# A second buffer for h, uneven last pieces, and another order of copies, projection and transposes for the first three groups of a fused block

## What was changed

`hT` becomes two buffers (the second lies where the unused `pj` lay), which the groups take in turn, and the copy of group n waits for the projection of group n - 2. The four last pieces of softplus cover 2, 4, 5 and 5 groups (8, 16, 20 and 20 pixels) instead of 4 each; the waits of `turn_h` follow them. VectorE's copy of group 0 stands behind the first of these pieces instead of the second. ScalarE's copy of group 2 stands ahead of the logarithm of group 0 instead of behind its root. TensorE projects group 0 ahead of the transposes of group 1 instead of behind them. The path of the projection through ScalarE and GpSimd (`proj_copy`, `pj`), which took no group, is taken out.

```diff
--- before.py
+++ after.py
@@ -143,10 +143,8 @@
         OD = 3
         outs = wk[:, 6 * RC:(6 + OD) * RC].rearrange("p (s r c) -> p s r c", s=OD, r=R)
         ysum = wk[:, 10 * RC:11 * RC].rearrange("p (r c) -> p r c", r=R)
-        hT = sb("hT", [128, R, C], f32)[:, :, :]
+        hT = [sb("hT", [128, R, C], f32)[:, :, :], rw[:, 0:RC].rearrange("p (r c) -> p r c", r=R)]
         acc = outs
-
-        pj = rw[:, 0:2 * RC].rearrange("p (s r c) -> p s r c", s=2, r=R)
 
 
         XLOADS = 8
@@ -299,7 +297,6 @@
         hT_fixed = sem("hT_fixed")
         wout_done = sem("wout_done")
         x1_ready = sem("x1_ready")
-        proj_out = sem("proj_out")
         st2 = sem("st2")
         ag2 = sem("ag2")
         log2 = sem("log2")
@@ -349,7 +346,8 @@
         CORNER_STEPS = [q for q in range(Q) if q * R // BH > BW - 1 - KS]
         PREP_ALL, PREP_EXPERTS = 12, 5
         CORNER_GATE, CORNER_DECAY = 8, 13
-        H_PIECES = 4
+        H_GROUPS = (0, 2, 6, 11, Q)
+        H_PIECES = len(H_GROUPS) - 1
 
         SETUP_STEPS = 7
         QB = 4
@@ -403,7 +401,7 @@
         def last_pieces(slots_of, k):
 
             first = (CHUNKS - BATCH) % VD
-            px = slice(k * NPX // H_PIECES, (k + 1) * NPX // H_PIECES)
+            px = slice(H_GROUPS[k] * R, H_GROUPS[k + 1] * R)
             return slots_of[:, first:first + BATCH].rearrange("p s (c n) -> p (s c) n", c=CH)[:, :, px]
 
         def last_v(k):
@@ -416,13 +414,12 @@
 
         QUARTERS = 4
         TURN_H, H_COPY, FIX, PROJECT, RESIDUAL, STAT_A, STAT_B, MOMENTS = 109, 102, 97, 92, 90, 80, 79, 76
-        PROJ_COPY = 90
         LOG_VAR, ROOT, MINUS, MEAN_ROOT, NORM_A, NORM_B, TURN_X, X_HIGH, X_LOW = 75, 72, 74, 70, 65, 62, 52, 51, 42
         ROUTER, ROUTE, LARGEST, GAP, PLACES, GAP_EXP, ONE_HOT = 33, 34, 30, 27, 24, 24, 20
         SHARE_SUM, SHARE_A, SPREAD, SPREAD_SUM = 21, 20, 17, 16
         BASE_MM, START_SUM = 3, 3
         SUM_PAIRS, SUM_TILE, FINAL = -8, -12, -23
-        VECTOR_STEPS = Q
+        EARLY_COPY = 2
         FILLERS, GAP_FILLERS, COLD_GROUPS = 22, 4, 3
         TURNS = range(-TURN_H, (Q + 2) * R * QUARTERS)
 
@@ -654,7 +651,7 @@
 
                 if n in CORNER_STEPS:
                     g.wait_ge(hT_ready, n + 1)
-                    g.tensor_tensor(hT[:, :, 0], hT[:, :, 0], fac[:, n * R // BH, n * R % BH:n * R % BH + R],
+                    g.tensor_tensor(hT[n % 2][:, :, 0], hT[n % 2][:, :, 0], fac[:, n * R // BH, n * R % BH:n * R % BH + R],
                                     ALU.mult).then_inc(hT_fixed, 1)
 
             def first_share(n):
@@ -678,12 +675,6 @@
                 wait_from_one(g, act_part, (n - TD + 1) * R)
                 g.tensor_tensor(wsel[:, n % TD], wt1[:, :, :],
                                 w1[:, :].unsqueeze(2).broadcast_to([128, R, E]), ALU.mult).then_inc(w_ready, 1)
-
-            def residual(n):
-                if n >= VECTOR_STEPS:
-                    g.wait_ge(proj_out, n - VECTOR_STEPS + 1)
-                    g.wait_ge(x2_in[n // LSTEPS], 16)
-                    g.tensor_tensor(x1[:, n], pj[:, n % 2], xin[:, n], ALU.add).then_inc(x1_ready, 1)
 
             def sum_pairs(n, r):
 
@@ -737,7 +728,7 @@
             g.wait_ge(h_ready, (BATCHES - 1) * BATCH)
             g.memset(xc[:, :, :, C - 1:C], 1.0).then_inc(ones_ready, 1)
 
-            pieces = ((minus_mean, MINUS), (mean_root, MEAN_ROOT), (share_gap, GAP), (share_sum, SHARE_SUM), (first_share, SHARE_A), (residual, RESIDUAL), (fix_corner, FIX), (spread, SPREAD), (spread_sum, SPREAD_SUM),
+            pieces = ((minus_mean, MINUS), (mean_root, MEAN_ROOT), (share_gap, GAP), (share_sum, SHARE_SUM), (first_share, SHARE_A), (fix_corner, FIX), (spread, SPREAD), (spread_sum, SPREAD_SUM),
                       (final, FINAL))
             for u in TURNS:
                 for n, r in due_tile(u, SUM_PAIRS):
@@ -875,20 +866,15 @@
                 last_exp(k)
                 last_log(k)
 
+            def copy_h(n):
+                a.wait_ge(t1_done, n + 1)
+
+                wait_from_one(a, wout_done, n - 1)
+                a.activation(hT[n % 2], PT, ACT.Identity, bias=eps_h[:, 0:1]).then_inc(hT_ready, 1)
+
             def h_copy(n):
-                if n == 0:
-                    return
-                a.wait_ge(t1_done, n + 1)
-
-                wait_from_one(a, wout_done, n)
-                a.activation(hT, PT, ACT.Identity, bias=eps_h[:, 0:1]).then_inc(hT_ready, 1)
-
-            def proj_copy(n):
-                if n >= VECTOR_STEPS:
-                    a.wait_ge(wout_done, n + 1)
-
-                    wait_from_one(a, x1_ready, n - 1)
-                    a.activation(pj[:, n % 2], PW, ACT.Copy).then_inc(proj_out, 1)
+                if n not in (0, EARLY_COPY):
+                    copy_h(n)
 
             def x_high(n):
                 a.wait_ge(t2_done, n + 1)
@@ -909,6 +895,8 @@
                     ins.then_inc(act_part, 1)
 
             def log_var(n):
+                if n == 0:
+                    copy_h(EARLY_COPY)
                 a.wait_ge(ag2, n + 1)
                 a.activation(lnv[:, n % 2, 0:R], mv[:, n % MD, 0:R, 1], ACT.Ln, bias=eps2[:, 0:1]).then_inc(log2, 1)
 
@@ -936,8 +924,7 @@
                 a.activation(eg2[:, :], gap[:, :], ACT.Exp).then_inc(e_ready, 1)
 
             pieces = ((h_copy, H_COPY), (log_var, LOG_VAR), (root, ROOT), (first_norm, NORM_A), (second_norm, NORM_B),
-                      (x_high, X_HIGH), (gap_exp, GAP_EXP),
-                      (proj_copy, PROJ_COPY))
+                      (x_high, X_HIGH), (gap_exp, GAP_EXP))
             for u in TURNS:
                 for e in range(AV):
                     for n, r in due_tile(u, -e):
@@ -1182,7 +1169,7 @@
             def last_softplus(k):
 
                 v.wait_ge(logp, (CHUNKS - BATCH) // PAIR + k + 1)
-                px, first = slice(k * NPX // H_PIECES, (k + 1) * NPX // H_PIECES), (CHUNKS - BATCH) * CH
+                px, first = slice(H_GROUPS[k] * R, H_GROUPS[k + 1] * R), (CHUNKS - BATCH) * CH
                 v.scalar_tensor_tensor(out=hs[:, first:C, px], in0=last_v(k), scalar=0.0,
                                        in1=last_l(k), op0=ALU.max, op1=ALU.add).then_inc(h_ready, 1)
 
@@ -1200,18 +1187,17 @@
                         softplus(k)
             def first_h_copy():
                 v.wait_ge(t1_done, 1)
-                v.tensor_scalar(hT, PT, EPS_SCAN, None, ALU.add).then_inc(hT_ready, 1)
+                v.tensor_scalar(hT[0], PT, EPS_SCAN, None, ALU.add).then_inc(hT_ready, 1)
 
             for k in range(H_PIECES):
                 last_softplus(k)
-                if k == 1:
+                if k == 0:
                     first_h_copy()
 
             def residual(n):
-                if n < VECTOR_STEPS:
-                    v.wait_ge(wout_done, n + 1)
-                    v.wait_ge(x2_in[n // LSTEPS], 16)
-                    v.tensor_tensor(x1[:, n], PW, xin[:, n], ALU.add).then_inc(x1_ready, 1)
+                v.wait_ge(wout_done, n + 1)
+                v.wait_ge(x2_in[n // LSTEPS], 16)
+                v.tensor_tensor(x1[:, n], PW, xin[:, n], ALU.add).then_inc(x1_ready, 1)
 
             def stat(n, r0, r1):
                 if r0 == 0:
@@ -1388,28 +1374,21 @@
                         spread_maxima(1)
 
             def turn_h(n):
-                p.wait_ge(h_ready, CHUNKS - BATCH + 1 + n * H_PIECES // Q)
+                p.wait_ge(h_ready, CHUNKS - BATCH + sum(1 for first in H_GROUPS if first <= n))
                 wait_from_one(p, hT_ready, n)
                 for r in range(R):
                     ins = p.transpose(PT[:, r], hs[:, :, n * R + r], identf[:, :])
                 ins.then_inc(t1_done, 1)
 
-            def projection_read(steps):
-
-                if steps > VECTOR_STEPS:
-                    p.wait_ge(proj_out, steps - VECTOR_STEPS)
-                else:
-                    wait_from_one(p, x1_ready, steps)
-
             def project(n):
                 p.wait_ge(hT_ready, n + 1)
                 wait_from_one(p, hT_fixed, sum(1 for q in CORNER_STEPS if q <= n))
 
-                projection_read(n)
+                wait_from_one(p, x1_ready, n)
                 wait_from_one(p, acc_init, issued(n, PROJECT, BASE_MM))
                 p.matmul(PW, ones3[:, :], brow[:, :].unsqueeze(1).broadcast_to([128, R, C]), start=True, stop=False)
                 for r in range(R):
-                    ins = p.matmul(PW[:, r], hT[:, r], wf[:, :], start=False, stop=r == R - 1)
+                    ins = p.matmul(PW[:, r], hT[n % 2][:, r], wf[:, :], start=False, stop=r == R - 1)
                 ins.then_inc(wout_done, 1)
 
             def turn_x(n):
@@ -1434,7 +1413,7 @@
             def base(n):
                 p.wait_ge(xTl_ready, n + 1)
 
-                projection_read(issued(n, BASE_MM, PROJECT))
+                wait_from_one(p, x1_ready, issued(n, BASE_MM, PROJECT))
                 wait_from_one(p, acc_init, n)
                 for r in range(R):
```

(5 more changed lines are left out.)

## What the kernel has to compute

```python
gate_A = sigmoid(conv7x7(ln(x), gA)); gate_B = sigmoid(conv7x7(ln(x), gB))
a = A_kernel_spatial * gate_A                 # not zero in one 7x7 corner of an image alone
b = conv7x7(ln(x), B) * gate_B
# 8 steps of h = c*h + v in log space, with the same c and v at each step:
log_z, log_coeffs = -softplus(-a), -softplus(a)
log_values = log_z + log(softplus(b) + 1e-6)
h = exp(scan(log_coeffs, log_values)[-1])
x1 = x + h @ W_out + b_out
t  = layernorm(x1)                            # per token, 128 channels
p, i = top_k(softmax(t @ router_w + router_b), 2); p = p / sum(p)
y  = x1 + sum_k p_k * (t @ expert_w[i_k] + expert_b[i_k])
```

## The kernel as it stood

| | us |
|---|---|
| time, median of 3 runs | 263.71 (263.27 to 266.45) |
| the profiled execution's own time | 262.83 |
| its span, slowest core (core 4) | 261.3 |
| spans of the 8 cores | 259.7 to 261.3 |
| PE / DVE / ACT / POOL busy in the span | 209.1 / 216.8 / 202.2 / 187.7 |
| end of the convolution stage, last softplus of `hs` | 115.3 |
| first matmul of the experts | 134.3 |
| TensorE's mean granted clock, by core | 0.971 to 0.987 |

### Its profile

One profiled execution on the slowest core, in us unless ns is written; L12 is line 12 of the kernel. 1 busy time (PEld: TensorE's weight loads), 2 busy tenths in 40 slices (PEclk: granted clock), 3 DMA queues, 4 the chain that ended last, 5 costly groups with the idle time before them and its releaser, 6 DMA issues.

```text
span 261.3 us, 8142 instructions; the slowest of 8 cores (259.7 to 261.3 us)
## 1 busy us (share of the span) xinstructions
PE 209.1 (80%) x1962; PEld 144.7 (55%) x1962; DVE 216.8 (83%) x853; ACT 202.2 (77%) x543; POOL 187.7 (72%) x397
## 2 busy tenths in 40 slices
PE   0005737597999999999789999999999998888780
PEld 0002212246999999667667667766667555444340
DVE  2688999978775765876789999999999999898865
ACT  2199979874267979657978899989999989866562
POOL 8933111416999964602356999999999999999994
PEclk9999997979999999999999999999999999999997
DMA  6936611188566763596000101111101111101112
GB/s 164 279 105 175 170 24 27 25 177 212 157 180 195 199 184 104 143 289 214 1 4 1 43 3 40 46 44 41 39 6 41 43 43 44 41 3 41 43 43 80
DMA packets 16642, 24.27 MB, mean 93 GB/s; under 512 B 7318, under 2 KB 8020, under 8 KB 16595
## 3 DMA queue, kind: packets, MB, share of 16 engines
q1 hardware_dynamic: 16595, 23.74, 32.1%
HBM read 19.01 MB, written 4.72 MB: 91 GB/s over the span
## 4 chain that ended last, share of the span: by engine, by line
PE 32%; DVE 31%; issue 19%; ACT 6%; DMA 5%; SPq 4%; DVEq 2%; ACTq 0%; POOL 0%; POOLq 0%
DVE work L1279 9%; PE PS L1380 6%; PE PS L1458 5%; DVE stats L1056 4%; PE PS L1460 4%; PE PS L1459 4%; DMA hs<-xb 3%; SPq L474 3%; PE PS L1412 2%; DVE mi L1259 2%; DMA toep<-tap_table 2%; DVE stats L1220 2%; PE PS L1347 2%; DVE XN L1237 2%; PE PS L1394 1%
## 5 line engine op out<-in xcount | busy, mean ns | idle before, releaser
L906 ACT ACTIVATE work<-PS,wsel 128x128 f32<-128x128 f32 x256 | 78.1, 385 | 16.0 <-PE PS L1460 10.8
L1279 DVE SCALAR_TENSOR_TENSOR work<-PS,wsel,work 128x128 f32<-128x128 f32 x192 | 64.0, 341 | 9.4 <-PE PS L1460 2.4
L1458 PE MATMUL PS<-weh,XN 128*128 128x384 f16 (+1 forms) x128 | 44.9, 351 | 7.9 <-DVE work L1279 6.1
L1380 PE MATMUL PS<-toep,XN 128*128 128x112 f16 x768 | 43.8, 220 | 1.8 <-DVE XN L1105 1.4
L1460 PE MATMUL PS<-weh,XN 128*128 128x384 f16 (+1 forms) x128 | 45.0, 352 | 0.0
L1459 PE MATMUL PS<-wel,XN 128*128 128x384 f16 (+1 forms) x128 | 45.0, 351 | 0.0
L1380 PEld LDWEIGHTS PS<-toep,XN 128*128 128x128 f16 x768 | 43.3, 98 | 2.1 <-issue 2.1
L692 POOL TENSOR_TENSOR work<-work 128x512 f32<-128x512 f32 x31 | 39.4, 1270 | 0.6 <-ACT work L906 0.6
L924 ACT ACTIVATE work<-XN,nmr,rstd 128x127 f32<-128x127 f32 x64 | 28.8, 528 | 0.0
L1347 PE MATMUL PS<-XN,perm 128*128 128x512 f16 x36 | 17.6, 489 | 13.2 <-DVE XN L1100 8.9
L1458 PEld LDWEIGHTS PS<-weh,XN 128*128 128x128 f16 x128 | 12.4, 97 | 25.8 <-issue 21.4
(11 more groups left out here) (158 smaller groups left out, 543.3 us busy)
## 6 DMA issues: line engine op xcount, KB each, us to landing
toep<-tap_table SPq DMA_DIRECT2D x64, 128.0 KB, 3.2
hs<-xb SPq DMA_DIRECT2D x9, 512.0 KB, 6.5
XN<-xt SPq DMA_DIRECT2D x8, 512.0 KB, 8.8
y<-work SPq DMA_DIRECT2D x15, 256.0 KB, 2.0
tap_table<-work SPq DMA_DIRECT2D x32, 16.0 KB
raw<-expert_w SPq DMA_DIRECT2D x1, 448.0 KB
wlast<-expert_w SPq DMA_DIRECT2D x1, 448.0 KB, 5.3
hs<-xb SPq DMA_DIRECT2D x1, 320.0 KB, 3.3
```

What stands on the lines that cost most here:

```text
L906: ins = a.activation(ys[:, r, e * C:(e + 1) * C], PY[2 * (r % 2) + 1][:, e * C:(e + 1) * C], ACT.Copy, scale=wsel[:, n % TD, r, DV + e:DV ...
L1279: v.scalar_tensor_tensor(out=acc[:, n % OD, r], in0=PY[2 * (r % 2)][:, e * C:(e + 1) * C], scalar=wsel[:, n % TD, r, e:e + 1], in1=acc[:, ...
L1380: ins = p.matmul(into[:, :, :, lo:hi], XN[:, c, xl, s * WB:s * WB + NBLK], taps[:, :, :, u:u + hi - lo, wl], start=t == 0, stop=t == len(t ...
L1458: p.matmul(bank, hi, wh[s], start=True, stop=False)
```

## Timing with the edit

Change in run time: -0.36%.

The changed kernel takes 262.94 us (median; before 263.74 us in the same comparison). The ratio is 0.9964, 95% interval 0.9948 to 0.998: about 0.95 us faster, between 0.5 and 1.4. Each kernel had one execution of its 20 that took over 280 us; the ratio leaves these two out.

The account below looks back on a forecast made before the run. The prediction took the loop as bound by PE and DVE (busy 26.21 and 25.85 of 26.60 us), so only ramp time counts: the loop starts 0.3 to 0.4 us earlier, 263.71 - 0.35, about 263.4 us; range 262.4 to 264.1.

Parts of the forecast that it names:

- The loop adds nothing: Loop, 143.4 to 170 us: the second h buffer adds no speed, as PE and DVE are busy 26.21 and 25.85 of 26.60 us.
- The start: Ramp: first transposes gain about 0.35 us behind the fillers, group 0's projection about 1.2, first residual and normalisation only 0.15.
- The step that failed: Ramp: fourth transposes lose their 0.35 us wait; the following projection, fillers and first normalised transposes move ahead by about 0.4 us.
- Giving back: After the ramp: the loop starts 0.3 to 0.4 us earlier and nothing gives it back.
- The way to slower: Ramp: larger last piece and reordered projection push the first residual behind 115.64; later steps inherit 0.3 us, ending at 264.0 us.

## Afterwards

### Why the prediction was right in direction and range but too small

The changed kernel takes 0.9964 of the time (0.9948 to 0.998), about 0.95 us less than 263.74. The forecast was 0.35 us less, 263.4 us. The range of 262.4 to 264.1 holds the measured 262.94. All times below are counted from the start of VectorE's last absolute value, the last step that the change doesn't touch, and are medians of eight cores in one profiled execution of each kernel. "The end" is the last sum of outputs on VectorE.

**The main cause.** ScalarE copied h of group 2 behind the root of group 0. TensorE's transposes of group 3 need the same PSUM bank and waited for this copy, the projection of group 2 came behind them in TensorE's order, and four fillers and the first transposes of normalised rows behind that. The change puts the copy ahead of the logarithm of group 0, so the copy (0.69 us) and the transposes leave this path. From the start of the root to the start of the projection of group 2 it took 1.64 us before (9.69 to 11.33) and takes 1.03 us after (9.51 to 10.54). That is 0.61 us; the other 0.18 us is the root itself, which starts earlier with the first residual. Together they are the 0.79 us that the projection gains, and 0.80 at the normalised transposes. With the copy alone put back behind the root, 0.61 of these 0.80 us were lost, and 0.60 us at the end. The kernel before with only the second buffer and the early copy had 0.63 of them. The other 0.17 came by the uneven pieces and the earlier projection of group 0, which bring the first residual forward.

**What the trace gives and what the times give.** By the traces the last sum comes 0.73 us earlier (149.76 to 149.03); the timed difference of 0.95 us has an interval that holds 0.73. What lies beyond the 0.73 isn't shown by any run. With the copy alone put back the timed ratio to the kernel before was 1.0018 (0.9996 to 1.004), against 0.9964 for the changed kernel in another comparison. The intervals don't overlap, so the times too say that the copy matters. The two ratios lie about 1.4 us apart, more than the 0.6 us of the trace, but their intervals are wide.

**The loop adds nothing: held.** The forecast said that the second buffer brings nothing in the loop, where TensorE and VectorE are full. In the 26.60 us that begin 143.4 us into the span, TensorE is busy 26.18 us on core 4, and was 26.21 before. With one buffer for h and all else as changed, 0.37 us were lost at the first normalised transposes and 0.40 at the end. So the second buffer is needed for part of the gain, in the ramp alone: the early copy of group 2 no longer waits for the projection of group 1.

**The start: held, with small errors.** Forecast was that the first transposes gain 0.35 us, as the fillers then hold TensorE until their recorded end; they gained 0.51. The fillers do set this start, but transposes can start 0.16 us ahead of the recorded end of the fillers in front of them (111.32 against 111.48 on core 4). On the two cores where the fillers end 0.4 us later, these transposes start 0.4 us later too. The projection of group 0 was to gain 1.2 and gained 1.28. The forecast said that most of this isn't passed on, because the first residual stands on VectorE behind the last softplus. It gained 0.18 (0.15 forecast), and the normalisation of group 0 gained 0.21 (0.15). With VectorE's copy and TensorE's projection of group 0 back in their old order and all else as changed, this projection came 0.86 us later and the end at 149.04 instead of 149.03. With four equal pieces of softplus alone the end came at 149.09: a small first piece brings TensorE's work forward, a larger last one delays the residual and the root. With both put back together the end came at 149.19, 0.16 us late, since the first residual was then back at 6.77. So either of the two is enough, and without both 0.16 us are lost.

**The step that failed: the size of what the freed transposes give.** The forecast took the gain of the projection of group 2 and of the fillers behind it as about 0.4 us, close to the 0.35 us that the trace of before shows as TensorE's wait ahead of the transposes of group 3. The measured gain is 0.80 us. A recorded wait is only the part that TensorE didn't cover: it ran 1.03 us of fillers just ahead, while the copy was already awaited by the rest of the chain. The change also brought TensorE's own work ahead of this point forward by 0.70 us (projection of group 1, 8.19 to 7.49), and the transposes start 0.16 us ahead of the recorded end of these fillers (118.46 against 118.63 on core 4), so they moved by 1.21: 0.35 + 0.70 + 0.16. With the copy put back and this lead kept, the same wait showed as 0.90 us instead of 0.35. The right sum follows the path to its next releaser: after the change the projection waits for GpSimd's mend of group 2, which comes one small step behind the root, and root to projection becomes 1.03 us. The forecast also gave the root a gain of 0.15 us but left it out of its sum, though this path hangs on the root: 0.18 of the 0.80 us came that way.

**Giving back: nearly nothing.** The forecast was that nothing gives the gain back. Of the 0.80 us, 0.80 are still there at the first expert matmul (25.42 to 24.62) and 0.73 at the end.

**The way to slower.** The forecast's way to a slower kernel was that a larger last piece pushes the first residual behind its old place, by about 0.3 us. The last softplus does end later (6.68 instead of 6.44), but the residual had waited for the projection until 6.77 and now starts at 6.59, so the room was there.

The Trainium skill, "Perfetto Trace Analysis", section "Optimization Strategies", advises that where the matmul engine idles on other engines, one should work on the engines that block the critical path. The trace agrees: with no matmul of the computation removed, an order on ScalarE alone was worth 0.6 us. The recorded idle time, 0.35 us, was a poor measure of that worth.

### What to carry to other kernels

Don't price a removed wait by the idle time that stands in front of it. Follow the path from the last common event (here the root of group 0) to the step that matters, once with the old releaser and once with the next one, and take the difference. In a ramp with in-order engines, a copy that frees a shared bank is worth moving ahead of small steps of an older group, if a buffer lets it go there; starting the first group earlier is worth only as much as the next common step moves: its projection came 1.28 us earlier here, and 0.17 us of that arrived. And put parts back together as well as one by one: two parts that each cost nothing when taken away alone cost 0.17 us when taken away together.

### What the runs showed of the hardware

**The granted clock can fall in the ramp, on single cores.** In the traces of the eight kernels (64 cores) TensorE's granted clock fell about 22 us behind the mark (the start of VectorE's last absolute value) on four cores: two of the kernel with the copy of group 2 alone put back, one of that with four equal pieces, one of that with the old order of group 0, none before or after the change. Busy time by stretch with the copy alone put back, first core 0 where it fell (length, PE busy, granted clock, DMA share, GB/s):

```profile
126.02:128.02 2.00, 1.49 (x13) 1.00 0.01 4
128.02:130.02 2.00, 1.35 (x19) 1.00 0.00 0
130.02:132.02 2.00, 1.99 (x10) 0.57 0.00 0
132.02:134.02 2.00, 1.84 (x17) 0.57 0.01 4
134.02:136.02 2.00, 2.00 (x26) 1.00 0.03 8
```

and core 1 of the same execution, where it didn't:

```profile
126.30:128.30 2.00, 1.50 (x13) 1.00 0.01 4
128.30:130.30 2.00, 1.37 (x19) 1.00 0.00 0
130.30:132.30 2.00, 1.88 (x13) 1.00 0.00 0
```

Ahead of the fall TensorE was busy 1.49 and 1.35 of 2 us on the one core and 1.50 and 1.37 on the other, so these rows don't tell the core that falls from the one that doesn't. In a stretch that lies wholly in the fall (equal pieces, core 7, 130.2 to 132.2 us) the granted clock is 0.50, the level of 1.2 GHz. A core that falls ends 0.9 to 1.1 us later: its last sum starts at 150.70 and 150.76 against a median of 149.63, at 150.02 against 149.09, and at 150.07 against 149.04. This is more than the whole change gives. The Trainium skill, "TensorE: Matmul & The Clock Gate", section "What's actually happening", names two levels, 1.2 and 2.4 GHz, and calls the lower one the default that activity releases; the stretches at 0.50 and 1.00 agree with the two levels, and what lowered the clock on these four cores isn't shown by these traces.

**The fillers' step.** At the full clock four filler matmuls of 512 columns take 0.86 us of the chain, 215 ns each. The Trainium skill, "TensorE: Matmul & The Clock Gate", section "Wait — 56ns, not 53.3ns?", has 215.7 ns from start to start for 512 columns at 2.4 GHz; the trace agrees. With the four fillers behind the projection of group 2 left out, the first normalised transposes came 0.39 us earlier and the last sum 0.35 us, less than 0.86, because the transposes then wait for ScalarE's normalisation (0.32 us on core 4). No core's clock fell in that one execution.

**The cores' marks differ more than the change gives.** With the same instructions ahead, the last absolute value starts anywhere from 107.23 to 110.11 us over the sixteen cores before and after. A gain of 0.7 us is therefore read from a mark on each core; the spans of a single execution would have shown a loss.
